# Turned rows made in the layer tails, a five-block node stage, and edge comparisons in groups of 512

### What is the reference?

```python
# stage 0: weighted messages, summed by destination
s0, s1 = x[src][:, :64], x[src][:, 64:].reshape(-1, 64, 3)
out0 = alpha * ((s0 * a0) @ w_00_0 + inv_sqrt3 * einsum('eim,em,io->eo', s1, a1, w_11_0))
out1 = alpha * (einsum('ei,io,em->eom', s0, w_01_1, a1) + einsum('eim,io->eom', s1 * a0, w_10_1))
msg = concat(out0, out1) * radial(edge_attr_10)
x = layernorm(x + segment_sum(msg, dst) / 4)
# stage 1: four attention layers over the edges
for i in range(4):
    hn = h * rsqrt(sum(h * h) + 1e-16)
    logits = beta[i] * sum(hn[src] * hn[dst])
    alpha = softmax of logits over the edges of each dst
    h = relu(segment_sum(alpha * h[src], dst))
x = layernorm(x + h)
# stages 2 and 3 (edge mean + MLP; edge MLP + batch norm) are as before
```

### What was edited?

In the edge loop four key tiles (512 edges) are spread into one bank and compared at once, so that a group of four (a quad) replaces a pair; the scattered writes of a quad carry one semaphore step of 64. The soon results go to a buffer of their own (soon_raw), and are copied into soon_times at the end of a round. The node stage turns the five blocks of the edge sums as they lie, and multiplies them with zero-padded weights, with the statistics and norm of five windows at a time beside the products. The norm block of the attention layers is dropped: at the end of a layer, windows that are done are scaled, turned and split for the next layer, and the few late pairs are done at the head of it. The late scatters are spread anew over the node stage and layer 0 (4 and 3 rounds of 8 where there were 10 and 6 of 4).

```diff
-SOON = [0, 2, 4, 6, 8, 10]
-KEPT = UNROLL - len(SOON)
+QUADS = UNROLL // 2
+SOON = [0, 2, 5, 7, 10, 12]
+KEPT = QUADS - len(SOON) // 2
+QE = 4 * P
-WITH_NODES = 10
-WITH_NORMS = 6
+WITH_NODES = 4
+WITH_NORMS = 3
+HEAD_PAIRS = [list(range(NPAIRS)), [5, 6, 12], [11, 12], [11, 12]]
...
-    def late_pairs(self, pool, tick, rounds):
+    def late_quads(self, pool, tick, rounds):
...
                 if m:
-                    pool.wait_ge(done, 32 * m)
+                    pool.wait_ge(done, 64 * m)
...
-                for t in (2 * pair, 2 * pair + 1):
+                for t in range(4 * quad, 4 * quad + 4):
...
                 def compare(i, b):
...
-                    if b == KEPT and not (isinstance(i, int) and i == 0):
-                        dve.wait_ge(soon_done, 32 * len(SOON) * i)
-                    for q in range(2):
+                    for q in range(4):
...
-                        last = nc.vector.scalar_tensor_tensor(junk[:, q, :], key_row(b % 2, 0, 2), mine,
+                        last = nc.vector.scalar_tensor_tensor(junk[:, q, :], key_row(quad % 2, 0, 4), mine,
...
                 def cells_soon(i):
...
+                    if not (isinstance(i, int) and i == 0):
+                        dve.wait_ge(soon_done, 32 * len(SOON) * i)
                     dve.wait_ge(spotted, i * 2 + 2)
+                    nc.vector.tensor_copy(soon_times[:], soon_raw[:])
...
     def layer0_nodes(self, ACC):
...
+                def turns(w):
+                    wait_pos(pe, moved, w - 2)
+                    for c in range(5):
+                        last = nc.tensor.transpose(turn_ps(w)[:, c * P:(c + 1) * P],
+                                                   ACC[:, w * ACW + c * P:w * ACW + (c + 1) * P], self.ident[:])
...
+                    for c, lo, hi in ((4, 0, 4), (3, 0, 3), (2, 0, 2), (0, 0, 2), (1, 2, 4)):
+                        last = nc.tensor.matmul(ps[:, 6 + w % 2, lo * MUL:hi * MUL],
+                                                turn[:, w % 3, c * P:(c + 1) * P],
+                                                wgt[:, c, lo:hi, :].rearrange("p c o -> p (c o)"), start=c == 4,
+                                                stop=c == 1)
...
     def attention(self, layer, T, HS, betas, places, ss):
...
+        late = HEAD_PAIRS[layer]
+        ahead_pairs = [i for i in range(NPAIRS) if i not in HEAD_PAIRS[layer + 1]] if layer < 3 else []
...
+            def scale_pair(dve, j, i, rows, norms, turns, signal):
...
+            def turn_pair(pe, j, i, rows, base, ready, freed, signal):
...
+            def high_pair(act, j, i, base, ready, signal):
...
+            def low_pair(dve, j, i, base, ready, signal):
...
                 window_part(W - 3, 0)
+                for j in range(len(ahead_pairs))[0:4]:
+                    tail(j)
                 window_part(W - 2, 1, ahead=False)
-                window_part(W - 1, 0, ahead=False)
+                for j in range(len(ahead_pairs))[4:8]:
+                    tail(j)
+                window_part(W - 1, 0, ahead=False, turns=range(len(ahead_pairs))[8:])
...
+                if layer == 0:
+                    self.late_quads(pool, tick, range(WITH_NODES, WITH_NODES + WITH_NORMS))
+                for h in range(HALVES):
+                    five = slice(h * W // HALVES, (h + 1) * W // HALVES)
+                    pool.wait_ge(h_high, h + 1)
+                    nc.gpsimd.tensor_tensor(HS[1][:, five, :], H[:, five, :], HS[0][:, five, :],
+                                            ALU.subtract).then_inc(h_low, 1)
```

More of the change, by code:

```diff
@@ L44 @@
 ORDER = [j // 2 + W // 2 * (j % 2) + j % 2 for j in range(W)]
+NPAIRS = -(-W // 2)
+HEAD_PAIRS = [list(range(NPAIRS)), [5, 6, 12], [11, 12], [11, 12]]
+AHEAD_SPANS = [[], [(0, 10), (14, 24)], [(0, 22)], [(0, 22)]]
+FIRST_CHUNKS = [list(range(8)), [0, 1, 2, 5, 6, 3, 4, 7], list(range(8)), list(range(8))]
+HALVES = 5
+AHEAD = 4
 AGAIN = 4096.0
@@ L47 @@
 CELLS = NPAD * NPAD
-CARRIED = CELLS + 4 * P
+CARRIED = CELLS + 8 * P
 CARRY = NPAD // P
@@ L419, in scatter @@
                         pool.sem_inc(tick, 1)
-                    if not (isinstance(g, int) and g == 0):
+                    if n % 2 == 0 and not (isinstance(g, int) and g == 0):
                         pool.wait_ge(soon_done, g * 32)
@@ L668, in body @@
                                                     None, ALU.is_equal).then_inc(hot, 1)
-                        if counted(s):
+                        if counted(s) and b % 2:
                             compare(i, b)
@@ L674, in body @@
                             factor(i, b + 2)
-                        if counted(s) and b == KEPT - 1:
+                        if counted(s) and b == 2 * KEPT - 1:
                             spots_kept(i)
@@ L732, in layer0_nodes @@
         nc, io, ps = self.nc, self.io, self.ps
[L733 to L736, removed]
+        loaded, scaled, tick = self.sem("b_loaded"), self.sem("b_scaled"), self.sem("b_tick")
+        blank = self.sem("b_blank")
+        turned, moved, mixed, resid = (self.sem("b_" + x) for x in ("turned", "moved", "mixed", "resid"))
+        consts, stats, var_ready, std_ready, inv_ready = (self.sem("b_" + x) for x in (
+            "consts", "stats", "var", "std", "inv"))
         scale = 1.679177 / (math.sqrt(2.0 * MUL) * math.sqrt(64.0) * math.sqrt(16.0))
+        fives = W // 5
         with ExitStack() as ctx:
[L739 to L744, removed]
+            wgt = self.sb(ctx, "wgt", [P, 5, 4, MUL])
+            turn = self.sb(ctx, "turn", [P, 3, ACW])
+            epsc = self.sb(ctx, "b_eps", [P, 1])
+            st, mv = self.sb(ctx, "b_st", [P, W, 6]), self.sb(ctx, "b_mv", [P, W, 2])
+            std = self.sb(ctx, "b_std", [P, W])
+            upper, under = slice(0, MUL), slice(MUL, P)
             block = ctx.enter_context(nc.Block())
@@ L754, in _ @@
+                sp.dma_start(wgt[upper, 1, 2, :], io["w_10_1"]).then_inc(loaded, 16)
+                sp.dma_start(wgt[under, 1, 3, :], io["w_10_1"]).then_inc(loaded, 16)
+                for m in range(3):
+                    sp.dma_start(wgt[under, 2 + m, 0, :], io["w_11_0"]).then_inc(loaded, 16)
+                    sp.dma_start(wgt[upper, 2 + m, 1 + m, :], io["w_01_1"]).then_inc(loaded, 16)
             @block.gpsimd
             def _(pool):
-                self.late_pairs(pool, tick, range(0, WITH_NODES))
+                self.late_quads(pool, tick, range(0, WITH_NODES))
@@ L758, in _, with turn_ps @@
+            def turn_ps(w):
+                return ps[:, 2 * (w % 3):2 * (w % 3) + 2, :].rearrange("p b n -> p (b n)")[:, 0:ACW]
             @block.tensor
             def _(pe):
[L760 to L766, removed]
-                                                   self.ident[:])
+                def turns(w):
[3 more added lines that the diff above has]
+                                                   ACC[:, w * ACW + c * P:w * ACW + (c + 1) * P], self.ident[:])
@@ L768, in turn_window, with mix @@
                     last.then_inc(turned, 1)
-                def mix_window(w, k):
+                def mix(w):
                     pe.wait_ge(moved, w + 1)
                     wait_pos(pe, resid, w - 1)
-                    for c in range(4):
-                        last = nc.tensor.matmul(ps[:, 2 + k, c * MUL:(c + 1) * MUL], turn[:, k, c * P:(c + 1) * P],
-                                                wgt[:, min(c, 1), :], start=True, stop=True)
-                    last.then_inc(mixed, 1)
@@ L782, in _ @@
+                    last.then_inc(mixed, 1)
+                turns(0)
+                turns(1)
+                pe.wait_ge(loaded, 160)
+                pe.wait_ge(scaled, 1)
+                for w in range(W):
+                    if w + 2 < W:
+                        turns(w + 2)
+                    mix(w)
             @block.scalar
             def _(act):
-                act.wait_ge(loaded, 64)
-                nc.scalar.mul(wgt[MUL:P, 0, :], wgt[MUL:P, 0, :], 1.0 / math.sqrt(3.0)).then_inc(scaled, 1)
@@ L796, in _ @@
+                act.wait_ge(consts, 1)
+                act.wait_ge(loaded, 160)
+                nc.scalar.mul(wgt[under, 2:5, 0, :], wgt[under, 2:5, 0, :], 1.0 / math.sqrt(3.0)).then_inc(scaled, 1)
+                for w in range(W):
+                    move(w)
+                    if w >= 8 and w % 5 == 3:
+                        root(w // 5 - 1)
+                root(fives - 1)
             @block.vector
             def _(dve):
-                vector_begin(dve)
-                def arrange(w, k):
-                    a = ACC[:, bass.ds(w * ACW, ACW)].rearrange("p (c i) -> p c i", i=MUL)
-                    s_ = stage[:, k, :].rearrange("p (c h i) -> p c h i", c=4, h=2)
-                    wait_pos(dve, turned, w - 1)
-                    nc.vector.tensor_tensor(vsum[:, k, :], a[:, 5, :], a[:, 7, :], ALU.add).then_inc(vsums, 1)
-                    nc.vector.tensor_copy(s_[:, 0, 0, :], a[:, 0, :])
```

(162 more changed lines are left out.)

238 lines of the change are left out of this document (93 added, 145 removed).

### What did one profiled run look like?

The page is one execution under the profiler, slowest core; times in us unless marked ns, Lnnn a source line. Parts: engine busy times, 40 slices in busy tenths (PEclk is TensorE's granted clock), DMA queues, the critical chain, the costliest instruction groups (busy, mean ns, idle before and its releaser), DMA issues. The chain is left out here.

```text
span 4167.1 us, 71780 instructions
## 1 busy us (share of the span) xinstructions
PE 3348.2 (80%) x19165; PEld 2328.6 (56%) x19165; DVE 2794.7 (67%) x6285; ACT 1758.4 (42%) x3318; POOL 2359.0 (57%) x1869
## 2 busy tenths in 40 slices
PE   2889899875278887789996899958999696877764
PEld 1555555544145554467774677735777454555542
DVE  7556566534367775588895888858888466666644
ACT  2778777751355554333333333323333221222223
POOL 2677777763777773135555355553555515777740
PEclk9999999975588888799997999979999898999997
DMA  9633333341389997399994999939999805555550
GB/s 384 192 80 75 74 80 74 83 36 0 93 204 226 223 221 189 82 215 227 232 233 67 219 230 230 231 62 213 233 230 229 151 6 160 158 158 158 158 84 31
DMA packets 1185256, 649.15 MB, mean 156 GB/s; under 512 B 964818, under 2 KB 1143164, under 8 KB 1181500
## 3 DMA queue, kind: packets, MB, share of 16 engines
q1 hardware_dynamic: 1020268, 516.54, 50.3%
q0 software_dynamic: 164816, 130.66, 18.8%
HBM read 371.08 MB, written 112.07 MB: 116 GB/s over the span
## 5 line engine op out<-in xcount | busy, mean ns | idle before, releaser
L1170 POOL DMA_INDIRECT sums<-l_total,l_place x450 | 742.3, 1650 | 705.0 <-issue 383.3
L1053 PE MATMUL ps<-Thi 128*128 128x400 f16 x1600 | 566.0, 354 | 201.2 <-DVE l_L L1210 170.0
L1072 PE MATMUL ps<-Hhi,l_PThi 128*128 128x256 f16 x2500 | 686.0, 274 | 6.3 <-DMA l_PTlo<-l_elo 6.3
L1072 PE MATMUL ps<-Hlo,l_PThi 128*128 128x256 f16 x2500 | 686.0, 274 | 0.0
L1072 PE MATMUL ps<-Hhi,l_PTlo 128*128 128x256 f16 x2500 | 685.8, 274 | 0.0
L1053 PE MATMUL ps<-Tlo,Thi 128*128 128x400 f16 x1600 | 565.5, 353 | 0.0
L291 POOL DMA_INDIRECT counts<-times,cell x280 | 479.8, 1713 | 151.2 <-issue 78.3
L1053 PE MATMUL ps<-Thi,Tlo 128*128 128x400 f16 x1600 | 563.1, 352 | 0.0
L407 POOL DMA_INDIRECT rows<-in_x_blocks,rec x440 | 423.8, 963 | 230.3 <-issue 116.9
L525 PE MATMUL ps<-prod,oh 128*128 128x512 f32 x880 | 506.6, 659 | 26.2 <-ACT prod L470 14.0
L1210 DVE SCALAR_TENSOR_TENSOR l_L<-ps,betas,l_L 128x400 f32<-128x400 f32 x800 | 479.6, 630 | 63.6 <-DMA l_L<-counts 22.4
(11 more groups left out here) (236 smaller groups left out, 5885.5 us busy)
## 6 DMA issues: line engine op xcount, KB each, us to landing
l_L<-counts SPq DMA_DIRECT2D x100, 1600.0 KB
counts<-zeros SPq DMA_DIRECT2D x25, 1600.0 KB, 9.5
counts<-l_L SPq DMA_DIRECT2D x25, 1600.0 KB, 5.9
l_ids<-in_ids SPq DMA_DIRECT2D x75, 384.0 KB
h_attr<-in_attr SPq DMA_DIRECT2D x220, 128.0 KB
l_attr<-in_attr SPq DMA_DIRECT2D x75, 192.0 KB
sums<-l_total,l_place POOLq DMA_INDIRECT x450
rows<-in_x_blocks,rec POOLq DMA_INDIRECT x440
```

The costliest lines, as they stand in the source:

```text
L1053: last = nc.tensor.matmul(ps[:, c % 4, 0:SC], T[a][:, t, q], T[b][:, t, cols], start=(t, a, b) == (0, 0, 0), stop=(t, a) == (1, 1))
L1072: last = nc.tensor.matmul(ps[:, 6 + k, 0:D], PT[a][:, k, t, :], HS[b][:, t, :], start=(t, a, b) == (0, 0, 0), stop=(t, a) == (W - 1, 1))
L1170: pool.indirect_dma_start(out=self.io["sums"], out_offset=bass.IndirectOffsetOnAxis(ap=place[:, k, q:q + 1], axis=0), in_=total[:, k, q, : ...
```

### How fast was the old version?

| what | value |
|---|---|
| median of three runs | 4167.99 us (4167.18 to 4178.88) |
| profiled execution | 4168.8 us, span 4167.1 us |
| PE busy | 3348.2 us, 80% |
| DVE busy | 2794.7 us, 67% |
| ACT busy | 1758.4 us, 42% |
| POOL busy | 2359.0 us, 57% |
| granted clock, mean | 0.897 of full |

### What was expected?

The prediction took GpSimd's gathers and scatters to bound the edge stage, and late scatters running one after another to weigh on the node stage and layer 0. Gains of 5 + 50 + 90 = 145 us gave 4022 us, range 3955 to 4090.

### What happened to the run time?

Change in run time: -4.3%.

The changed kernel takes 3987.11 us (median of four runs, 3982.9 to 3993.32) where the kernel before takes 4169.15 us (four runs on the same chip). The ratio is 0.9566, 95% interval 0.9547 to 0.9586: faster by 182 us. The profiled execution took 3993.32 us, its span is 3991.6 us, and the mean granted clock rose from 0.897 to 0.927.

A forecast was written before the change was run, and what follows sets the result against it.

The forecast's parts named there:

- GpSimd sets the pace of the edge stage, and the comparisons' 88 us wait is a symptom: Edge stage: GpSimd's gathers and soon scatters fill 768 of some 850 us; moving the comparisons' wait gains only 5 us.
- Comparing 512 columns costs VectorE 105 us more, which hides behind GpSimd: Edge stage: an estimated 750 ns per 512-column comparison, 400 times, adds some 105 us on VectorE, hidden behind GpSimd.
- the way in which the time could have ended on the slower side: Comparisons' 105 us don't hide, node-stage products at low clock cost 40 us, half the layer gains: about 4220 us; slower 0.03.
- The node stage and layer 0 give 50 us together: Node stage and attention layer 0: shorter late-scatter waits, the dropped norm block and the node stage's fused norm gain 50 us.
- Layer 0 loses its norm block, so loads and scores start sooner: Attention layer 0: without a separate norm block, loads and scores start sooner; counted within the 50 us, not sized alone.
- Half of the remaining waits of the late scatters disappear, 35 us: Node stage and layer 0: groups of eight late scatters in flight instead of four halve remaining waits, about 35 us.
- 35 us, plus a stage change, less 7 us, 30 at each of three boundaries, 90 in all: Start of layers 1 to 3: the separate block vanishes, most pairs turn in the previous layer's idle tail; 90 us gained.

### Why was the prediction right?

The main cause has two parts. **Up to the end of attention layer 0 the time is that of GpSimd's chain of gathers and scattered writes, and the change takes some 80 us out of that chain: 12 in the edge stage, 69 in the node stage, none in layer 0. Between layers 1, 2 and 3 it takes 100 us, most of it by merging the block that scales, turns and splits the rows into the block of the layer's windows.** Up to GpSimd's last write to the count table its idle time fell from 501.6 to 396.8 us, while its busy time rose by 26.4 us. In every kernel measured, the last square of layer 0 (ScalarE's last work there) comes 102 to 107 us after that write, however long the stages before it took; in one of them (3990.8 us, below) the layer's own windows had become the limit as well.

*"GpSimd sets the pace of the edge stage, and the comparisons' 88 us wait is a symptom": right.* The wait vanished, and the stage became 12 us shorter, not 88: ScalarE's wait for gathered rows rose from 28 to 100 us instead. The gain was put at 5 us. With the smaller groups of scatters put back the stage was 4 us longer; the other 8 us have no cause shown.

*"Comparing 512 columns costs VectorE 105 us more, which hides behind GpSimd": right.* One takes 746 ns (750 forecast), the sum rose by 99 us, and the stage became no longer. So the way in which the time could have ended on the slower side, wider comparisons in bursts and fuller products at the low clock, did not come about: the node stage had a granted clock of 0.88, and TensorE no longer waited in every window of it. (The time given for that case, 4220 us, does not follow from its own terms: 4168 and 105 and 40, less half of the 90 us between layers, is 4268.)

*"The node stage and layer 0 give 50 us together": too little, and put in the wrong place.* The node stage alone gave 69 us. The forecast counted its norm, but not that its windows were a chain through VectorE's rearranging at half clock (4.4 to 4.8 us each; 1.97 us after) during which GpSimd, done with its 40 scatters, had nothing to do for 61 us. With the old node stage put back the kernel took 4046.6 us; with that same slow stage and 32 more of the late scatters (the writes to the count table after the edge loop) in it, 3990.8 us, within the noise of the changed kernel's 3987.1. The stage matters by what it lets GpSimd do. That 50 came as near to 69 as it did is partly luck, as 35 of it stood for shorter waits of the scatters.

*"Layer 0 loses its norm block, so loads and scores start sooner": the step that failed.* Layer 0 runs from 974 to 1643 us, as long as its norm block and windows were before (1054 to 1723 us). With the norm blocks put back (4088.3 us), the block of its windows began 64 us later and ended 1.5 us sooner. Its windows wait for the scatters, which come no earlier for an early start of the scores: from the first exponential to the last square the changed kernel takes 613 us, the kernel before 570. With 32 more scatters done ahead of it (the run of 3990.8 us) it takes 550 us, and the loads of the counts wait 4 us where the changed kernel's wait 122. Some 60 us of waiting is thus left in the changed kernel's layer 0, and at 550 us its own windows, one every 22 us, set the time.

*"Half of the remaining waits of the late scatters disappear, 35 us": the size was nearly right.* With four instead of eight in flight the kernel took 4017.1 us, and the last table write came 31.5 us later, 27 of them in the late chain. It does not show in the length of layer 0: the layer has 8 scatters more (248 for 240), and more of them are long. The waits for late scatters fell from 53.5 to 1.2 us, but their busy time rose from 479.8 to 508.0 us and their issue time from 78.3 to 89.5 us.

*"35 us, plus a stage change, less 7 us, 30 at each of three boundaries, 90 in all": right in size, with the wrong weight on its parts.* Measured: 34.0, 30.8 and 41.0 us, 105.8 in sum, and 5.7 us lost inside the layers. The forecast gave the idle tail of the layer before as the place where most pairs of windows are turned. But with nothing turned in the tail, and all 13 pairs at the head of the merged block, the kernel took 4007.9 us: of the 106 us the merging alone keeps 82, the tail adds 24. The merged head takes 14 us where the separate block took 34; it works in pairs of windows with four banks in flight. And the first load of the table for layer 2 goes out 14 us after the last square of layer 1, where it went out 50 us after it, behind the separate block. What each of the two is worth was not separated. (The forecast took 2299.5 us for the first exponential; that is the table load ahead of it, and the exponential starts at 2300.8.)

The sum, 145 us forecast and 182 measured, was thus right in its direction. By the traces it was short by 7 us in the edge stage, by 19 up to the end of layer 0, where the node stage stood for more than was counted, and by 10 between the layers.

### What carries over to other kernels?

Ask which engine's chain runs through several stages, and price a stage by what it lets that engine do: the slow node stage with 64 of GpSimd's scatters in it cost as little here as the fast one with 32 (3990.8 and 3987.1 us). That ends where the next limit stands: with 64 scatters ahead of it, layer 0 already ran at the pace of its own windows. A wait that is named in the profile can be the symptom of a chain elsewhere; taking it away moves the wait (VectorE's 88 us vanished, ScalarE's rose from 28 to 100) and gains only what the chain gains (12). Short set-up work ahead of a loop was worth more merged into the loop's block (82 us) than hidden in the idle tail besides (24 us).

### What did the runs show of the hardware?

A late scatter takes 1.55 us, but some take 2.1 to 4.7 us. Two timelines of the changed kernel in layer 0, GpSimd and VectorE:

```profile
1104.62 1.55 POOL L299 DMA_INDIRECT counts<-times,cell  x1 [0.30 <-issue]
...
1120.75 1.55 POOL L299 DMA_INDIRECT counts<-times,cell  x1 [0.30 <-issue]
1122.61 4.69 POOL L299 DMA_INDIRECT counts<-times,cell  x1 [0.30 <-issue]
```

```profile
1104.01 3.49 DVE L1317 TENSOR_REDUCE l_mx<-l_L 128x1 f32<-128x3200 f32 x1
...
1122.38 3.49 DVE L1294 SCALAR_TENSOR_TENSOR l_L<-l_L 128x3200 f32<-128x3200 f32 x1 [2.27 <-ACT l_L L1180]
```

The long scatter starts under a VectorE instruction that reads two inputs from SBUF, the short one under a reduction, which reads one. All 59 late scatters of the changed kernel that took over 1.8 us start while such a two-input instruction of the attention runs (a scalar_tensor_tensor of 3.49 us or a tensor_tensor of 0.98 us), and each ends 1.42 to 1.43 us after that instruction does: here 1122.38 + 3.49 + 1.43 = 1127.30. So the scatter waits the instruction out. The 38 that start under the reduction take 1.55 to 1.57 us. What counts is which of the two starts first: 39 more scatters were already running when such an instruction began, and none of them took over 1.57 us. The scalar_tensor_tensor takes 3.49 us in all 25 windows of layer 0, whichever was first. In the kernel before, 39 scatters took over 1.8 us, and each again ends 1.42 to 1.43 us after such an instruction. Taken over 1.55 us each, the long ones cost 73 us after and 45 before, which is the rise in busy time that ate part of the gain from larger groups.

The Trainium skill, "SBUF — State Buffer", section "Who interferes with whom", says that a VectorE instruction with two SBUF inputs contends with a GpSimd instruction that reads SBUF. These traces agree, as 1.55 us becomes up to 4.69 us, if the scatter counts as such a reader; no run here shows which of its accesses waits.
